# Shared root and reciprocal for the three norms of a retention block, and 768 exact-half columns of its running sums

## What was changed

ScalarE's square root and VectorE's reciprocal of the group norm (tile s-1) and of the two layer norms (tiles s-2 and s-4) become one root over up to 18 columns and one reciprocal over them, late in the slot. The layer norms' squares are scaled so that one factor fits all three sums. The scale of the second layer norm goes from GpSimd to ScalarE, one slot later, directly behind the scale of the first. GpSimd's scale of the group norm moves from the end of a slot to the start of the next. kv_hi and kv_lo grow from 512 to 768 columns, and TensorE takes 256 instead of 512 columns in float32. In the last slot the shared root and reciprocal come in two pieces, and the last tiles keep separate ones.

```diff
@@ -44,6 +44,7 @@
 W_SCALE_MIN = 1e-5
 N_ROT = 4 * C + H
 HALF = KV // 2
+N_SPLIT = HALF + 256
 N_SMALL = HID + C + RANK + 1
@@ -129,8 +130,8 @@
         vhat = sb("vhat", [P, 3, C])
         kv = sb("kv", [P, 3, KV])
-        kv_hi = sb("kv_hi", [P, 2, HALF], f32r)
-        kv_lo = sb("kv_lo", [P, 2, HALF], f32r)
+        kv_hi = sb("kv_hi", [P, 2, N_SPLIT], f32r)
+        kv_lo = sb("kv_lo", [P, 2, N_SPLIT], f32r)
         tri_r = sb("tri_r", [P, P], f32r)
         prod = sb("prod", [P, 2, H * DH * (DH + 1)])
@@ -140,9 +141,9 @@
         og_sq = sb("og_sq", [P, C])
-        head_sq = sb("head_sq", [P, H])
-        head_sd = sb("head_sd", [P, H])
-        head_rstd = sb("head_rstd", [P, H])
+        sums = sb("sums", [P, H + 2])
+        sds = sb("sds", [P, H + 2])
+        rstds = sb("rstds", [P, 2, H + 2])
         og_n = sb("og_n", [P, C])
         oT = sb("oT", [C, P])
         squares = sb("squares", [P, 2, C])
...
@@ -202,6 +204,13 @@
         def heads(ap):
             return ap.rearrange("p (h d) -> p h d", d=DH)
+        def rstd_count(t, lag):
+            return t + lag + (lag > 1 and t + lag == NT - 1)
+        def head_rstd(t):
+            return rstds[:, (t + 1) % 2, 0:H]
         def slots():
@@ -289,20 +298,21 @@
                 pool.wait_ge(s_hi, t)
                 if t >= 3:
-                    pool.wait_ge(s_cum, 2 * (t - 2) + 1)
-                nc.gpsimd.tensor_tensor(out=kv_lo[:, t % 2, :], in0=kv[:, t % 3, 0:HALF],
+                    pool.wait_ge(s_cum, 2 * (t - 1))
+                nc.gpsimd.tensor_tensor(out=kv_lo[:, t % 2, :], in0=kv[:, t % 3, 0:N_SPLIT],
                                         in1=kv_hi[:, t % 2, :].bitcast(f32), op=ALU.subtract).then_inc(s_lo, 1)
             def group_norm_scale(t):
-                pool.wait_ge(s_hrstd, t + 1)
+                pool.wait_ge(s_rstd, rstd_count(t, 1))
                 if t >= 1:
                     pool.wait_ge(s_oT_ps, t)
                 nc.gpsimd.tensor_tensor(out=heads(og_n[:, :]), in0=heads(o_sb[:, t % TPB, :]),
-                                        in1=head_rstd[:, :].unsqueeze(2).to_broadcast([P, H, DH]),
+                                        in1=head_rstd(t).unsqueeze(2).to_broadcast([P, H, DH]),
                                         op=ALU.mult).then_inc(s_ogn, 1)
             def layer_norm_2_scale(t):
-                pool.wait_ge(s_rrstd[1], t + 1)
+                pool.wait_ge(s_rrstd[1], t - ta + 1)
+                pool.wait_ge(s_x2, t)
                 if t >= 4:
                     pool.wait_ge(stored[t % 4], 16 * (t // 4))
                 nc.gpsimd.tensor_tensor(out=x2[:, t % 4, :], in0=z[:, t % 4, :],
@@ -316,16 +326,15 @@
             for s, t1, t2, t3, t4 in slots():
                 if s == 0:
                     split_low(1)
+                if t2 is not None:
+                    group_norm_scale(t2)
                 if s + 2 < NT:
                     rotary_sum(s + 2)
                 if 1 <= s < NT - 1:
                     split_low(s + 1)
                 if s + 2 < NT:
                     outer(s + 2)
-                if t1 is not None:
-                    group_norm_scale(t1)
-                if t4 is not None:
-                    layer_norm_2_scale(t4)
+            group_norm_scale(tc)
             for t in (ta, tb, tc):
                 layer_norm_2_scale(t)
@@ -357,17 +366,38 @@
                 act.wait_ge(s_kv, t + 1)
                 if t >= 3:
-                    act.wait_ge(s_cum, 2 * (t - 2) + 1)
-                act.activation(kv_hi[:, t % 2, :], kv[:, t % 3, 0:HALF], ACT.Copy).then_inc(s_hi, 1)
+                    act.wait_ge(s_cum, 2 * (t - 1))
+                act.activation(kv_hi[:, t % 2, :], kv[:, t % 3, 0:N_SPLIT], ACT.Copy).then_inc(s_hi, 1)
             def group_norm_square(t):
                 act.wait_ge(s_o, t + 1)
                 act.activation(og_sq[:, :], o_sb[:, t % TPB, :], ACT.Square).then_inc(s_ogsq, 1)
-            def group_norm_root(t):
-                act.wait_ge(s_hsq, t + 1)
-                act.activation(head_sd[:, :], head_sq[:, :], ACT.Sqrt, bias=eps_sb[:, 0:1],
-                               scale=1.0 / DH).then_inc(s_hsd, 1)
+            def roots(lo, hi, t1, t2, t4):
+                if lo == 0:
+                    act.wait_ge(s_hsq, t1 + 1)
+                if t2 is not None:
+                    act.wait_ge(s_rsq[0], t2 + 1)
+                if t4 is not None:
+                    act.wait_ge(s_rsq[1], t4 + 1)
+                if t1 is not None and t1 >= 1:
+                    act.wait_ge(s_rstd, t1 + (lo > 0 or t1 == td))
+                act.activation(sds[:, lo:hi], sums[:, lo:hi], ACT.Sqrt, bias=eps_sb[:, 0:1],
+                               scale=1.0 / DH).then_inc(s_sd, 1)
+            def row_square(t, n):
+                act.wait_ge(s_z if n else s_y_ps, t + 1)
+                act.activation(squares[:, n, :], z[:, t % 4, :] if n else bank_y[:, 0:C], ACT.Square,
+                               scale=0.25, accum_out=sums[:, H + n:H + n + 1]).then_inc(s_rsq[n], 1)
+            def layer_norm_2_scale(t):
+                act.wait_ge(s_rstd, rstd_count(t, 4))
+                if t >= 4:
+                    act.wait_ge(stored[t % 4], 16 * (t // 4))
+                act.activation(x2[:, t % 4, :], z[:, t % 4, :], ACT.Copy,
+                               scale=rstds[:, t % 2, H + 1:H + 2]).then_inc(s_x2, 1)
             def oT_out(t):
@@ -395,11 +425,11 @@
                                scale=1.0 / C).then_inc(s_rsd[n], 1)
             def layer_norm_1_scale(t):
-                act.wait_ge(s_rrstd[0], t + 1)
+                act.wait_ge(s_rstd, rstd_count(t, 2))
                 if t >= 4:
                     act.wait_ge(s_z, t - 3)
                 act.activation(x1[:, t % 4, :], bank_y[:, 0:C], ACT.Copy,
-                               scale=row_rstd[:, 0, t % 4:t % 4 + 1]).then_inc(s_x1, 1)
+                               scale=rstds[:, t % 2, H:H + 1]).then_inc(s_x1, 1)
             def relu_out(t, n=HID):
@@ -424,6 +454,8 @@
                     qT_out(s)
                 if t3 is not None:
                     layer_norm_1_scale(t3)
+                if s >= 5:
+                    layer_norm_2_scale(s - 5)
                 if t1 is not None:
                     group_norm_square(t1)
                 if s + 1 < NT:
@@ -432,14 +464,18 @@
                     oT_out(t2)
                 if t3 is not None:
                     x1T_out(t3)
-                if t1 is not None:
-                    group_norm_root(t1)
+                if s == NT - 1:
+                    roots(0, H, t1, None, None)
                 if attends:
                     inter_out(s)
                 if t2 is not None:
-                    layer_norm_root(t2, 0)
+                    row_square(t2, 0)
                 if t4 is not None:
-                    layer_norm_root(t4, 1)
+                    row_square(t4, 1)
+                if s == NT - 1:
+                    roots(H, H + 2, t1, t2, t4)
+                elif t1 is not None:
+                    roots(0, H + (t2 is not None) + (t4 is not None), t1, t2, t4)
                 if t3 is not None and s < NT - 1:
                     relu_out(t3)
                     relu_square(t3)
...
@@ -533,15 +570,24 @@
             def group_norm_sums(t):
                 dve.wait_ge(s_ogsq, t + 1)
-                nc.vector.tensor_reduce(out=head_sq[:, :], in_=heads(og_sq[:, :]), axis=AX.X,
+                if t >= 1:
+                    dve.wait_ge(s_sd, t)
+                nc.vector.tensor_reduce(out=sums[:, 0:H], in_=heads(og_sq[:, :]), axis=AX.X,
                                         op=ALU.add).then_inc(s_hsq, 1)
-            def group_norm_rstd(t):
-                dve.wait_ge(s_hsd, t + 1)
-                nc.vector.reciprocal(head_rstd[:, :], head_sd[:, :]).then_inc(s_hrstd, 1)
+            def reciprocals(n, i, lo, hi):
+                dve.wait_ge(s_sd, n)
+                if n >= 3:
+                    dve.wait_ge(s_ogn, n - 2)
+                if n >= 4:
+                    dve.wait_ge(s_x1, min(n - 3, tb))
+                if n >= 6:
+                    dve.wait_ge(s_x2, min(n - 5, ta - 1))
+                nc.vector.reciprocal(rstds[:, i, lo:hi], sds[:, lo:hi]).then_inc(s_rstd, 1)
             def layer_norm_rstd(t, n):
-                dve.wait_ge(s_rsd[n], t + 1)
+                dve.wait_ge(s_rsd[n], t - (ta if n else tc) + 1)
                 i = slice(t % 4, t % 4 + 1)
                 nc.vector.reciprocal(row_rstd[:, n, i], row_sd[:, n, i]).then_inc(s_rrstd[n], 1)
...
@@ -653,22 +703,22 @@
                 if t1 is not None:
                     group_norm_sums(t1)
                 times_q(s, 1)
-                if t1 is not None:
-                    group_norm_rstd(t1)
+                if s == NT - 1:
+                    reciprocals(s, s % 2, 0, H)
                 if t4 is not None:
                     ffn_residual(t4)
                 sum_d(s)
-                if t2 is not None:
```

(41 more changed lines are left out.)

## What the kernel has to compute

```python
q, k, v = proj(Wq), proj(Wk), proj(Wv)            # q, k then rotated by position
qk = einsum('bhtd,bhsd->bhts', q, k) / sqrt(DH) * decay
out = einsum('bhts,bhsd->bhtd', qk, v)
out = (out - mu) * rsqrt(var + EPS)               # over the 8 channels of a head
out = (out * gn_weight + gn_bias) @ Wo.T
x = layernorm(x + out)                            # no weight, EPS = 1e-5
h = bitlinear(x, w_fc) + gate * (x @ v.T @ fast_b.T @ u.T)
x = layernorm(x + bitlinear(relu(h) ** 2, w_proj))
```

## The kernel as it stood

| what | value |
|---|---|
| median of 3 runs | 113.74 us (113.3 to 113.9) |
| the profiled execution: its own time, its span | 114.25 us, 112.5 us |
| busy share of the span: PE, DVE, ACT, POOL | 84%, 77%, 65%, 64% |
| 35 to 98 us, waits of PE's weight load for the normed x of ScalarE (L401) | 5.1 us in 11 waits |
| the same, ScalarE's squares (L391) for PE's bank_y | 5.7 us in 12 waits |
| the same, GpSimd's kv_lo (L293) for ScalarE's kv_hi | 4.2 us in 8 waits |
| the same, VectorE's head_rstd (L541) for ScalarE's head_sd | 3.8 us in 12 waits |

### Its profile

How to read it: one execution, slowest core, us unless ns; L and a number is a source line. 1 busy time by engine, 2 the same in 40 slices (tenths; PEclk the granted TensorE clock), 3 DMA queues, 4 the chain that set the end, 5 groups by cost and what they waited for, 6 DMA issues and landing times. The chain is left out here.

```text
span 112.5 us, 2102 instructions
## 1 busy us (share of the span) xinstructions
PE 94.9 (84%) x548; PEld 70.7 (63%) x548; DVE 86.6 (77%) x218; ACT 72.8 (65%) x251; POOL 72.1 (64%) x82
## 2 busy tenths in 40 slices
PE   0256992399999999999999999999999988949950
PEld 0113241169577778778696877869687685939940
DVE  0009999999498898898989789898978957856541
ACT  4200022022277797988989798898979889797670
POOL 1006575609468999898989999898999951110030
PEclk9999999855999999999999999999999999999996
DMA  2999200000000000000000000100000000000011
GB/s 72 211 411 370 104 0 0 0 0 0 0 0 3 6 0 0 29 0 23 6 23 23 1 23 0 32 3 23 16 7 23 0 23 10 19 25 1 0 39 54
DMA packets 3930, 4.45 MB, mean 40 GB/s; under 512 B 448, under 2 KB 3008, under 8 KB 3920
## 3 DMA queue, kind: packets, MB, share of 16 engines
q1 hardware_dynamic: 3632, 4.08, 11.4%
q10 hardware_dynamic: 288, 0.26, 0.8%
HBM read 3.29 MB, written 1.05 MB: 39 GB/s over the span
## 5 line engine op out<-in xcount | busy, mean ns | idle before, releaser
L285 POOL TENSOR_TENSOR kv<-qk,vhat 128x1024 f32<-128x1024 f32 (+1 forms) x16 | 30.9, 1932 | 0.2
L271 POOL TENSOR_TENSOR qk<-rot_c,rot_s 128x256 f32<-128x256 f32 x16 | 11.7, 729 | 17.1 <-DVE rot_s L492 17.1
L293 POOL TENSOR_TENSOR kv_lo<-kv,kv_hi 128x512 fp32r<-128x512 f32 x15 | 19.1, 1271 | 5.3 <-ACT kv_hi L361 5.0
L512 DVE TENSOR_TENSOR prod<-bank_cum,qk 128x512 f32<-128x512 f32 x32 | 21.8, 682 | 0.0
L522 DVE TENSOR_REDUCE o_sb<-prod 128x128 f32<-128x1152 f32 (+1 forms) x16 | 21.0, 1314 | 0.2
L725 PE MATMUL bank_cum<-kv,tables_sb 128*128 128x512 f32 x34 | 19.5, 657 | 1.8 <-DVE prod L512 1.8
L700 PE MATMUL bank_qkv<-wqkvT,xT 128*128 128x384 f32 x32 | 15.6, 573 | 5.5 <-DVE vhat L500 3.3
L361 ACT ACTIVATE kv_hi<-kv 128x512 fp32r<-128x512 f32 x15 | 9.4, 624 | 11.0 <-POOL kv L285 11.0
L783 PE MATMUL bank_h<-x1T,w1T 128*128 128x128 f32 x108 | 14.3, 275 | 0.0
L308 POOL TENSOR_TENSOR x<-z,row_rstd 128x128 f32<-128x128 f32 x15 | 6.0, 400 | 11.9 <-DVE row_rstd L546 11.9
L783 PEld LDWEIGHTS bank_h<-x1T,w1T 128*128 128x128 f32 x108 | 13.2, 192 | 0.0
(11 more groups left out here) (96 smaller groups left out, 205.6 us busy)
## 6 DMA issues: line engine op xcount, KB each, us to landing
xT<-in_x_t SPq DMA_DIRECT2D x4, 256.0 KB, 7.7
out_x<-x SPq DMA_DIRECT2D x16, 64.0 KB, 1.5
tables_sb<-in_consts SPq DMA_DIRECT2D x1, 792.0 KB, 8.2
ffn_in<-in_w_ffn SPq DMA_DIRECT2D x1, 512.0 KB, 6.6
tables_sb<-in_consts SPq DMA_DIRECT2D x1, 328.0 KB, 5.8
w_vo_sb<-in_w_vo SPq DMA_DIRECT2D x1, 129.0 KB, 2.8
centre_sb<-in_consts ACTq DMA_DIRECT2D x1, 128.0 KB, 3.0
wqkvT<-in_w_qk ACTq DMA_DIRECT2D x1, 128.0 KB, 5.5
```

What stands on the lines that cost most here:

```text
L271: nc.gpsimd.tensor_tensor(out=qk[:, t % 3, :], in0=rot_c[:, t % 2, :], in1=rot_s[:, t % 2, :], op=ALU.add).then_inc(s_qk, 1)
L285: nc.gpsimd.tensor_tensor(out=kv[:, i, h0 * DH * DH:KV].rearrange("p (h e d) -> p h e d", h=H - h0, e=DH), in0=k_b, in1=v_b, op=ALU.mult). ...
L293: nc.gpsimd.tensor_tensor(out=kv_lo[:, t % 2, :], in0=kv[:, t % 3, 0:HALF], in1=kv_hi[:, t % 2, :].bitcast(f32), op=ALU.subtract).then_inc ...
L512: nc.vector.tensor_tensor(out=dst, in0=bank_cum[n][:, :].rearrange("p (h e d) -> p h e d", h=hh, e=DH), in1=q_b, op=ALU.mult).then_inc(s_p ...
```

## On the chip

Run time went up by 2.7%.

The changed kernel takes 116.88 us (median) against 113.82 us: 1.0269 of the time before, with a 95% interval of 1.0222 to 1.0315. All ratios and intervals here compare executions in the faster of two states alone, which leaves out one of four of the changed kernel (119.09 us), one of four of the kernel with the added activation ahead of the squares, and five of ten of the kernel with the shared root alone. The profiled execution took 116.78 us with a span of 114.9 us; the granted clock of TensorE is 0.96 in both profiles.

A forecast was written before the change was run, and what follows sets the result against it. Rings through several engines, no engine alone, were taken to set the slot; the two-slot ring grows by 0.86 less slack 0.4, to 5.2 us a slot against 4.98, +2.2 us over about ten slots: 116.0 us, between 112.8 and 118.0.

The forecast's parts named there:

- a ring of waits that is two slots long: Middle of the kernel, og_n through TensorE, ScalarE and GpSimd back to og_n: 9.96 us, predicted to lengthen to 10.4.
- The sum of the ring: Two-slot ring: kv_lo 0.6, kv_hi 0.25, added scale 0.3, less one root 0.29, is +0.86, less slack 0.4.
- a slack of 0.4: Two-slot ring before the change: og_n done at 65.06, the x beside it only at 65.59, taken as about 0.4 us.
- the forecast +0.22 for a slot: Middle slots, set by the two-slot ring: 5.2 us a slot predicted against 4.98 before.
- the lost root: ScalarE's list, in both rings: one root fewer, predicted to save 0.29 us, at most that in the one-slot ring.
- The step that fell short: Whole kernel: about ten slots have both ends of the two-slot ring, +2.2 us, the kernel's ends nearly unchanged.
- What GpSimd gives up: GpSimd's scale of 0.40 us lies in its wait for kv_hi (0.49), so removing it was predicted to buy nothing.
- The way to the other side: Two-slot ring has more slack than read; lost root and fewer reciprocals give some 0.1 us a slot: 112.8 us; faster 0.20.
- the ring of one slot: ScalarE's x, transpose and projection on TensorE, ScalarE's squares, roots, ReLU, next x: 5.10 us, shortened by 0.29 at most.

## Review

### Why the prediction was right, and where it fell short

**The main cause.** The change is slower (1.027 of the time before) because 256 more columns in kv_hi and kv_lo, and the scale that now stands ahead of kv_hi on ScalarE, lengthen a ring of waits that is two slots long: GpSimd's scaled group norm og_n, TensorE's transposes and products, ScalarE's squares, root and ReLU, its next x (the scaled result of the first layer norm) and kv_hi, GpSimd's kv_lo and outer product, and og_n again. It went from 9.96 to 10.44 us in one pair of slots and from 9.81 to 10.18 in the next, and eight slots in the middle from 39.55 to 41.26 us. With one more activation of ScalarE in this ring the eight slots took 42.39 us, with the same activation in a wait of ScalarE for TensorE, where the ring runs through TensorE, 41.25 us, and with the scale moved out of the ring, behind kv_hi, 40.08 us. So of the 1.71 us that these slots lost, 1.18 come back when the scale alone is moved.

**The sum of the ring.** It was predicted as +0.46 us: 0.6 for kv_lo, 0.25 for kv_hi, 0.3 for the added scale, less one root of 0.29 and a slack of 0.4. Measured in the same pair of slots were 0.55, 0.21, 0.29 (start of the scale to start of what follows), less 0.17 and 0.40: +0.48. The next pair gained only 0.37, and the forecast +0.22 for a slot came out at +0.21 on average (41.26 less 39.55, over eight). The slack was taken as about 0.4 from rows that lie 0.53 apart, and no reason was given for the lower figure; from og_n to the squares it was 3.15 us before and 2.75 after, so it did measure 0.40. Three of the other terms were sized a little off, kv_hi's by 0.04 us. kv_lo was scaled as if nearly all of its 1.27 us went with the columns, but it took 1817 ns for 768 columns and 1272 for 512, so an added column costs (1817 - 1272) / 256 = 2.13 ns. The Trainium skill, in GPSIMD Engine Reference, section 3.1 on elementwise work, gives about 2.6 cycles per element for an operation with two inputs, at the engine's 1.2 GHz; 256 of them would be an estimate of 0.55 us, and the trace agrees. And the lost root gave 0.17, not 0.29: from the squares to the next x it was 2.52 us before (67.81 to 70.33) and 2.35 after (68.84 to 71.19). ScalarE's rows of the kernel before:

```profile
67.81 0.28 ACT L391 ACTIVATE squares<-bank_y 128x128 f32<-128x128 f32 x1 [0.49 <-PE bank_y L763]
...
68.61 0.19 ACT L391 ACTIVATION_READ_ACCUMULATOR squares<-z 128x1 f32 x1
...
68.83 0.29 ACT L394 ACTIVATE row_sd<-row_sq,eps_sb 128x1 f32<-128x1 f32 x1
```

and of the changed kernel:

```profile
68.84 0.28 ACT L392 ACTIVATE squares<-bank_y 128x128 f32<-128x128 f32 x1 [0.24 <-PE bank_y L819]
...
69.31 0.19 ACT L392 ACTIVATION_READ_ACCUMULATOR squares<-z 128x1 f32 x1
...
69.67 0.31 ACT L386 ACTIVATE sds<-sums,eps_sb 128x18 f32<-128x18 f32 x1 [0.17 <-ACT squares L392]
```

The shared root starts 0.17 us after the squares ahead of it have read out their sum (69.50), where a separate root started 0.03 us after (68.80). Why it waits longer was not tried.

**The step that fell short.** The prediction put the whole loss on ten slots of the ring (+2.2 us) and left the ends of the kernel nearly as they are. In the two traces the last instructions start 2.45 us apart. The eight slots in the middle give 1.71 of it and the slot ahead of them, in which GpSimd already waits for kv_hi, 0.35; counted with them, the ring gives 2.06 in nine slots. From slot 2 to slot 4 another 0.48 us are lost outside the ring: GpSimd has no wait for kv_hi there, and the longer kv_lo makes its own list longer, 4.74 us a slot against 4.58 and 4.42 before. The start and the end come to -0.21 and +0.12. The medians lie 3.06 us apart, 0.6 more than the traces show, as the profiled execution of the kernel before took 0.43 us more than its median and that of the changed kernel 0.10 less. So of the 0.9 us between the 116.0 predicted and the 116.9 measured the traces place only 0.25, the difference of 2.45 and 2.2; the rest is this distance between profiled executions and medians, and what makes it stays open.

**What GpSimd gives up.** The prediction said that the scale taken off GpSimd buys nothing since it lay in a wait for kv_hi. Against the kernel before that held, for GpSimd waited up to 0.50 us for kv_hi in most slots. But it hid a second limit. With the columns alone, and the scale still on GpSimd, the kernel took 1.0266 of the time before, and GpSimd then works through without any idle time, 5.10 us from one kv_lo to the next. Taking the scale off brings this list to 4.74 us, and the ring, which the same scale lengthens on ScalarE, then sets 5.16 a slot. One limit was exchanged for another of nearly the same size. With the columns there, the shared root and the move bring nothing as they stand (41.26 us for the eight slots, against 41.03 with the columns alone); with the scale behind kv_hi they would bring 0.95 us (40.08).

**The way to the other side.** The prediction named, as the strongest case for a faster kernel, that the lost root would shorten the ring of one slot, from x to x on ScalarE. It exists: with the shared root and the moved scale but 512 columns the eight slots took 38.78 us instead of 39.55, and from x to x it was 4.99 us instead of 5.10. The whole took 0.9895 of the time before (0.9838 to 0.9952), though the medians of all executions, 113.28 and 113.38 us, hardly differ. The two-slot ring is shorter there but not out of the picture: TensorE's weight load still waited 5.4 us for og_n in 12 waits, against 2.1 us for x in 7. With the columns a slot can still take 4.99 us from x to x (66.20 to 71.19), but the next one takes 5.46 (71.19 to 76.65), as og_n is done only at 71.96 there and x at 71.55; so the gain is gone, and the time stands 2.7% above that of the kernel before.

**What the columns were to buy.** TensorE's work did get shorter: from the start of the first product of a slot's running sums to the end of the last it was 1.57 us before (64.08 to 65.65) and 1.38 after (65.22 to 66.60). None of it came out as time, since TensorE then waits for og_n: 5.8 us of its weight load's waits, where 3.7 were before. TensorE wasn't the limit before either, though the profile shows it busy for all of the 41 us from 47 to 88 us: with the shared root alone, and the same products, it shows the same 41.00 us, and yet the eight slots took 0.77 us less.

### What to carry to other kernels

When several engines are each busy for two thirds of the span and more, look for the rings: follow one tile from engine to engine until the chain comes back to the same instruction, divide the length by the number of slots it takes, and price a change by what it adds to each ring, less the slack that this ring had; the longest ring then sets the slot. The same instruction, here an added activation on ScalarE, can cost 0.14 us a slot at one place of an engine's list and nothing a few instructions later, so before work is moved to a less busy engine, see on which side of that engine's wait it will stand. And test the parts of a change one by one: here one part alone was no slower, and by up to 1% faster, the other alone 2.7% slower, and so was the whole.

### What the runs showed of the hardware

A scale by one factor per row, from one SBUF tile to another, took ScalarE 0.397 us for 128 columns, where the square of 128 columns took 0.30; start to start it was 0.30 against 0.20. The Trainium skill, in ScalarE: Activation LUTs, section What ACT_TABLE_LOAD costs, gives 186 ns and 0.833 ns per column, 93 ns more for an operand that is a pointer to one value per partition, and an overlap of 93 ns between neighbours; by that the scale would be an estimate of 0.386 us, 0.293 of it start to start, and the trace agrees with both.
